# Group 5 of a recommendation tower: picked in the first and third chunk, gathered in the second and fourth

## The chip, the core and the metric

One core of one Trainium2 chip runs the whole program. The metric is the device time of one execution in microseconds (us); lower is better. TensorE (PE in the profile), VectorE (DVE), ScalarE (ACT) and GpSimd (POOL) run their own instruction streams and wait for each other by semaphores.

## What is computed

2048 samples have 40 ids each. Each id fetches a row of 32 numbers from its own table (1,000 to 125,000 rows). For each of the 780 pairs of fields a 32x32 matrix joins the two rows to one number, the 780 numbers go through a dense layer of width 16, a layer norm, and a small three-layer network.

```python
e = stack([tbl_f[ids[:, f]] for f in range(40)], axis=1)      # 2048 x 40 x 32
t = einsum('bpe,pef->bpf', e[:, idx_i], W)                    # 780 pairs, 32x32 each
p = einsum('bpf,bpf->bp', t, e[:, idx_j])
h = p @ dense_w + dense_b                                     # 16 wide
z = (h - mean) * rsqrt(var + 1e-3) * gamma + beta
h = concatenate([z, dense_ctx], axis=1)
y = relu(relu(h @ W_top1 + b_top1) @ W_top2 + b_top2) @ W_top3
```

## The kernel before

The batch is cut into four **chunks** of 512 samples. The 40 fields form ten **groups** of four (4 x 32 numbers fill the 128 partitions), and the 45 pairs of groups together with five diagonal steps make 50 **pairs** per chunk, numbered 0 to 49. The pairs are ordered by their higher group: group 5 is first used in pair 12, group 6 in pair 18, group 7 in pair 24, group 8 in pair 32, group 9 in pair 40.

A pair runs over three engines. TensorE makes `t = x W` in two halves (`products`, L651, matmuls L661 or, diagonal, L668), each into one of three slots of PSUM (`T_RING`). VectorE multiplies each half by the partner's columns into `u` (`multiply`, L518, two per pair). TensorE then sums `u` over the dense weights (`sums`, L678) one pair later. So the order on TensorE within pair p is: products of p, side work of p, sums of p-1. Products of a half wait for the multiply three halves earlier; sums wait for their own multiplies.

The columns of a group reach SBUF in one of two ways, chosen per chunk by `KINDS`:

- **Gathered (G).** GpSimd issues 16 indirect DMAs per group (L295), one after the other through all groups of all chunks, with 12 slots to run ahead. VectorE transposes the result (`cols`, L524) in the pair that `COLS_AT` names, and waits there until the 16 have landed. VectorE takes its instructions in order, so this wait holds every multiply behind it.
- **Picked (P).** The tables are small (up to 1,280 rows) and lie in SBUF, split in three bf16 parts. A **block** is a slab of 128 rows of the four tables. For each block a one-hot matrix `hot` (128x2048) is made either by VectorE in one instruction (L557) or by ScalarE in two (L383, L386); `by_vector` says which. TensorE then runs 12 bf16 matmuls per block (`pick`, L646) that add into the PSUM bank `side_ps`, and ScalarE copies the sum out (`cols_out`, L364). Groups 0, 1 and 3 have eight blocks, group 5 has ten. The one-hot ring holds four blocks: block n waits until block n-4 is used.

`side_ps` is one bank, shared in turn by the picked groups and by the steps of the small network of the chunk before (`MLP_PLACES`: pairs 3, 4 and 16 to 28). The order is written by hand. The picks for chunk c+1 stand in chunk c, in the pairs that `PICK_AT` names; VectorE makes its one-hot three pairs ahead (`VECTOR_LEAD`), ScalarE four (`HOT_LEAD`). Chunk 0's own picks stand ahead of the loop and in its pairs 1 to 11. In the last chunk no picks are left.

In the kernel before, group 5 is picked for chunks 0 and 1 and gathered for chunks 2 and 3. So chunk 0 carries 34 blocks for chunk 1, and chunks 1 and 2 carry 24 each.

```python
KINDS = ["PPGPGPGGGG"] * 2 + ["PPGPGGGGGG"] * (CHUNKS - 2)
```

Of the kernel before, what the change touches and what calls it, by code (L numbers as in the profile page):

```python
# [18 lines left out]
CHUNKS = BATCH // CB  # L19
# [3 lines left out]

KINDS = ["PPGPGPGGGG"] * 2 + ["PPGPGGGGGG"] * (CHUNKS - 2)
PICK_S = [s for s in range(GROUPS) if KINDS[0][s] == "P"]
GATHER_S = [s for s in range(GROUPS) if KINDS[-1][s] == "G"]
PICK_P = 128
# [5 lines left out]

PICKS = [(c, PICK_S.index(s)) for c in range(CHUNKS) for s in range(GROUPS) if KINDS[c][s] == "P"]
GATHERS = [(c, s) for c in range(CHUNKS) for s in range(GROUPS) if KINDS[c][s] == "G"]

# [43 lines left out]

TURN_AT = {(0, 4): 6}
for _c in range(1, CHUNKS):
    TURN_AT.update({(_c, 6): 16, (_c, 8): 26})
TURN_AT[1, 9] = 27
for _c, _s in GATHERS:
    if (_c, _s) in TURN_AT:
        COLS_AT[_c][TURN_AT[_c, _s]] = (_c, _s)
# [3 lines left out]
        COLS_AT[_c - 1][NP - 3] = (_c, _s)  # L93
    else:
        COLS_AT[_c][0] = (_c, _s)
PICK_AT = [{13 + n + n // 12: [(min(n // 8, 3), n - 8 * min(n // 8, 3))] for n in range(34)},
           {p: [(g, v)] for g, at in enumerate((6, 30, 40)) for v, p in enumerate([*range(at, at + 4), *range(at + 5, at + 9)])}]

OWN_PICKS = {1: [(2, 0), (2, 1), (2, 2)], 2: [(2, 3), (2, 4), (2, 5)], 3: [(2, 6), (2, 7)],
# [5 lines left out]

def picks_at(c, p):

    return PICK_AT[min(c, 1)].get(p, []) if c + 1 < CHUNKS else []

# [19 lines left out]

def by_vector(c, g, v):

    if c == 0:
        return g < 2 or v % 4 != 1
    return v % 4 == 0


def hots_made(c, g, v, vector):

    return sum(by_vector(*block) == vector for block in BLOCKS[:block_no(c, g, v) + 1])


def side_uses():

    out = [("pick", 0, 0)]
    for c in range(CHUNKS):
        for p in range(NP):
            if c == 0 and p in OWN_PICKS:
                out += [("pick", 0, g) for g, v in OWN_PICKS[p] if v == 0]  # L150
            if c > 0:
                out += [("mlp", c - 1, n) for n, places in enumerate(MLP_PLACES) if places[0] == p]
            out += [("pick", c + 1, g) for g, v in picks_at(c, p) if v == 0]
    return out
# [5 lines left out]
def tower(nc, ids, pick_ids, wide_scratch, pick_tables, iota, base_rows, dense_ctx, table, w_pairs, dense_w, dense_b, gamma, beta, center,  # L160
          average, w1, b1, w2, b2, w3, out):
    ctx = ExitStack()
    with ctx:
# [91 lines left out]
        def group_no(c, s):  # L255

            return PICKS.index((c, PICK_S.index(s))) + 1 if KINDS[c][s] == "P" else GATHERS.index((c, s)) + 1

        def group_ok(c, s):
            return pick_ok if KINDS[c][s] == "P" else cols_ok  # L260

# [94 lines left out]
        def _(act):  # L356
# [99 lines left out]
            for p in range(OWN_LEAD):  # L456
                for g, v in OWN_PICKS.get(p, []):
                    if not by_vector(0, g, v):
                        hots(0, g, v)
            for c in range(CHUNKS):  # L460
                for p in range(NP):
                    if c == 0:
                        for g, v in OWN_PICKS.get(p, []):
                            if v == PICK_V[g] - 1:
                                cols_out(0, g)
                        for g, v in OWN_PICKS.get(p + OWN_LEAD, []):
                            if not by_vector(0, g, v):
                                hots(0, g, v)
                        if p in SPLIT_AT:
                            for half in (0, 1):  # L470
                                (split_high if p == SPLIT_AT[0] else split_mid)(3, half)
                    if c > 0:
                        if p == 1:
                            act.wait_ge(small_in, 16 * len(small))
                            sums_out(c - 1)
                            load_dense(c - 1)
                        if p == Z_AT:
                            for j in range(BT):
                                norm_out(c - 1, j)
                        for n, places in enumerate(MLP_PLACES):  # L480
                            if p == places[-1]:
                                mlp_step(c - 1, n, side_ps[:, :])
                    for g, v in picks_at(c, p):
                        if v == PICK_V[g] - 1:
                            cols_out(c + 1, g)
                    for g, v in picks_at(c, p + HOT_LEAD):
                        if not by_vector(c + 1, g, v):
                            hots(c + 1, g, v)
# [389 lines left out]
```

## Time and profile before

| | |
|---|---|
| time, median of 3 runs | 595.58 us (595.48 to 596.01) |
| time of the profiled execution | 595.64 us |
| its span, first to last instruction | 593.8 us |
| mean granted TensorE clock | 0.994 |
| TensorE busy | 570.3 us (96%) |
| VectorE busy | 531.7 us (90%) |
| GpSimd busy | 402.7 us (68%) |
| ScalarE busy | 300.6 us (51%) |

Matmuls overlap, and their ends are modelled, so the share of TensorE says that it is seldom left alone, not that it is at its peak. GpSimd's busy time is that of its gathers; between two gathers it shows 0.3 us of issue time, from the first microseconds to 532 us, with no other wait. In the timelines, a name such as `t_ps<-x_cols,w_sb` is out<-in, and the number behind x counts instructions that are shown as one row; a float32 matmul of the program stands as two.

### The profile page before, as it was taken

Reading aid. Unit: us, or ns where it says so; the run is one execution under the profiler, and the core shown is the slowest. Engines: PE = TensorE matmul, PEld = TensorE weight load, DVE = VectorE, ACT = ScalarE, POOL = GpSimd, SP = SyncE. Lnnn points to the kernel's source line nnn. Section 1 sums busy time; section 2 is a strip of 40 time slices with the busy share of each in tenths; the row PEclk is TensorE's granted clock in tenths of the full one; section 3 lists DMA queues with packets and bytes.
Section 4 is the critical chain, followed back from the end, with each engine's and each line's share of the span. In section 5 each row is a group of like instructions: output and inputs, shape, how many; then the busy total and the mean of one; then the engine's idle time right before and its main releaser. Section 6 shows DMA issues by size and latency. Waiting matters only on the chain.

```text
span 593.8 us, 12452 instructions
## 1 busy us (share of the span) xinstructions
PE 570.3 (96%) x5335; PEld 163.7 (28%) x5335; DVE 531.7 (90%) x516; ACT 300.6 (51%) x222; POOL 402.7 (68%) x421
## 2 busy tenths in 40 slices
PE   2799998999999999999999999999999999999997
PEld 1232222222223322222222322222222222222223
DVE  6999997989999998799999988799999998799972
ACT  3563898899926930099935931089941101000012
POOL 6777777777777777777777777777777777760000
PEclk9998998999999999999999999999999999999999
DMA  8497211211011020102011020000000000000000
GB/s 234 129 233 219 49 22 43 50 15 49 14 51 17 14 50 15 14 15 50 14 49 17 16 51 14 14 15 14 14 14 17 14 14 14 15 13 0 1 1 1
DMA packets 19750, 23.80 MB, mean 40 GB/s; under 512 B 8800, under 2 KB 16432, under 8 KB 19440
## 3 DMA queue, kind: packets, MB, share of 16 engines
q1 hardware_dynamic: 6224, 16.00, 8.9%
q0 software_dynamic: 13344, 6.90, 8.0%
q8 instruction: 42, 0.69, 0.5%
q10 hardware_dynamic: 128, 0.11, 0.1%
q14 instruction: 12, 0.10, 0.0%
HBM read 23.03 MB, written 0.07 MB: 39 GB/s over the span
## 4 chain that ended last, share of the span: by engine, by line
PE 80%; ACT 7%; DVE 7%; issue 4%; DMA 1%; SPq 0%; DVEq 0%; ACTq 0%
PE t_ps L661 30%; PE h_ps L678 26%; PE side_ps L646 11%; DVE u L518 5%; PE side_ps L712 4%; PE t_ps L668 3%; ACT hot L383 3%; ACT hot L386 3%; PE side_ps L709 2%; DVE hot L557 1%; PE t_ps L787 1%; PE t_ps L646 1%; DMA iota_sb<-in_iota 1%; DVE parts L547 0%; DVE x_rows L542 0%
## 5 line engine op out<-in xcount | busy, mean ns | idle before, releaser
L518 DVE TENSOR_TENSOR u<-t_ps,x_cols 128x1024 f32<-128x1024 f32 x400 | 465.2, 1215 | 40.7 <-PE t_ps L661 35.3
L295 POOL DMA_INDIRECT x_rows<-in_table,index x416 | 401.8, 966 | 128.6 <-issue 126.2
L661 PE MATMUL t_ps<-x_cols,w_sb 32*128 32x512 f32 x1440 | 226.9, 641 | 2.6 <-DVE u L518 1.3
L678 PE MATMUL h_ps<-u,dw 128*16 128x512 f32 x1600 | 213.9, 597 | 0.2
L383 ACT ACTIVATE hot<-wide,iota_sb 128x2048 bf16<-128x2048 f16 x66 | 131.4, 1991 | 17.6 <-PE side_ps L646 15.8
L386 ACT ACTIVATE hot<-hot 128x2048 bf16<-128x2048 bf16 x66 | 126.1, 1911 | 2.1
L661 PEld LDWEIGHTS t_ps<-x_cols,w_sb 32*128 32x128 f32 x1440 | 71.4, 183 | 162.4 <-DVE u L518 80.8
L646 PE MATMUL side_ps<-hot,parts 128*32 128x512 bf16 x1296 | 90.3, 394 | 13.6 <-DVE hot L557 10.6
L678 PEld LDWEIGHTS h_ps<-u,dw 128*16 128x16 f32 x1600 | 38.4, 96 | 98.2 <-issue 62.5
L646 PEld LDWEIGHTS side_ps<-hot,parts 128*32 128x32 bf16 x1296 | 26.9, 97 | 101.0 <-issue 55.6
L426 ACT ACTIVATE hid<-side_ps,b_sb 128x512 f32<-128x512 f32 x6 | 4.1, 689 | 70.5 <-PE side_ps L712 70.5
L557 DVE TENSOR_SCALAR hot<-wide,iota_sb 128x2048 bf16<-128x2048 f16 x50 | 37.1, 764 | 0.4 <-PE side_ps L646 0.4
L395 ACT ACTIVATE h_sums<-h_ps,db 128x512 f32<-128x512 f32 x4 | 2.7, 687 | 65.9 <-PE h_ps L678 65.9
L424 ACT ACTIVATE hid<-side_ps,b_sb 128x512 f32<-128x512 f32 x12 | 8.3, 689 | 46.4 <-PE side_ps L709 46.4
L668 PE MATMUL t_ps<-x_cols,w_sb 32*32 32x512 f32 x640 | 25.8, 599 | 2.0 <-DVE u L518 2.0
L712 PE MATMUL side_ps<-hid,w_sb 128*128 128x512 f32 x48 | 27.0, 645 | 0.0
L364 ACT ACTIVATE x_cols<-side_ps 128x512 f32<-128x512 f32 x13 | 7.7, 593 | 32.7 <-PE side_ps L646 32.7
L524 DVE STREAM_TRANSPOSE x_cols<-x_rows 128x512 f32<-128x512 f32 x26 | 18.2, 701 | 0.0
L709 PE MATMUL side_ps<-z_cols,w_sb 32*128 32x512 f32 x24 | 12.5, 600 | 0.0
L712 PEld LDWEIGHTS side_ps<-hid,w_sb 128*128 128x128 f32 x48 | 7.1, 188 | 18.2 <-issue 18.2
L668 PEld LDWEIGHTS t_ps<-x_cols,w_sb 32*32 32x32 f32 x640 | 6.1, 103 | 20.6 <-DVE u L518 12.1
L413 ACT ACTIVATE z_cols<-ln_z,beta_sb,gamma_sb 16x128 f32<-16x128 f32 x12 | 5.9, 489 | 11.2 <-DVE ln_z L537 11.0
(53 smaller groups left out, 81.0 us busy)
## 6 DMA issues: line engine op xcount, KB each, us to landing
wide<-wide_scratch SPq DMA_DIRECT2D x14, 512.0 KB
x_rows<-in_table,index POOLq DMA_INDIRECT x416, 2.4
x_rows<-in_pick_tables SPq DMA_DIRECT2D x3, 512.0 KB, 5.3
dw<-in_dense_w SPq DMA_DIRECT2D x4, 336.0 KB, 11.5
w_sb<-in_w_pairs SPq DMA_DIRECT2D x1, 1216.0 KB, 20.2
w_sb<-in_w_pairs SPq DMA_DIRECT2D x1, 960.0 KB, 17.4
w_sb<-in_w_pairs SPq DMA_DIRECT2D x1, 704.0 KB, 12.0
x_rows<-in_pick_tables SPq DMA_DIRECT2D x1, 640.0 KB, 3.9
```

What stands on the lines that cost most here:

```text
L295: pool.indirect_dma_start(x_rows[:, ring_of(c, s), n, :], None, table, bass.IndirectOffsetOnAxis(ap=index[:, j, c, n:n + 1], axis=0),).the ...
L383: nc.scalar.activation(hot[:, n % HOT_RING, :, :], wide[:, pick_n % 2, :, :], ACT.Square, bias=iota_sb[:, 1, iota_of(g, v)]).then_inc(hot_ ...
L386: nc.scalar.activation(hot[:, n % HOT_RING, :, :], hot[:, n % HOT_RING, :, :], ACT.Relu, bias=1.0, scale=-1.0).then_inc(hot_act, 1)
L518: nc.vector.tensor_tensor(u[:, n % U_RING], t_ps[:, n % T_RING], x_cols[:, g:g + 1, :].to_broadcast([128, 2, CB]), ALU.mult).then_inc(u_ok, 1)
L524: nc.vector.transpose(x_cols[:, x_of(c, s), :], x_rows[:, ring_of(c, s), :, :].rearrange("p n e -> p (n e)"))\
L557: nc.vector.tensor_scalar(hot[:, n % HOT_RING, :, :], wide[:, pick_n % 2, :, :], iota_sb[:, 0, iota_of(g, v)], None, ALU.is_equal).then_in ...
L646: last = nc.tensor.matmul(pick_ps(c, g)[r * EMB:(r + 1) * EMB, :], parts[g][:, part, at:at + EMB], hot[:, n % HOT_RING, r, :], start=v == ...
L661: last = nc.tensor.matmul(t_ps[:, n % T_RING, i, :], w_sb[rows, at:at + ROW], x_cols[rows, x_of(c, a), :], start=True, stop=True)
L668: last = nc.tensor.matmul(t_ps[cols, n % T_RING, i, :], w_sb[rows, w + t * EMB:w + (t + 1) * EMB], x_cols[rows, x_of(c, b if half else a), ...
L678: last = nc.tensor.matmul(h_ps[32 * r:32 * r + DENSE, :], dw[:, 4 * p + r, :], u[:, n % U_RING, i, :], start=p == 0, stop=p == NP - 1)
L709: last = nc.tensor.matmul(ps, w1_sb[0:2 * DENSE, m * 128:(m + 1) * 128], z_cols[:, :], start=True, stop=True)
L712: last = nc.tensor.matmul(ps, w2_sb[:, k, m * 128:(m + 1) * 128], hid1[:, k, :], start=k == 0, stop=k == M1 - 1)
```

## The change

`KINDS` alternates, so group 5 is picked for chunks 0 and 2 and gathered for chunks 1 and 3. The number of picked blocks, gathers and matmuls over the whole program stays. Three tables follow.

- `PICK_AT` becomes one table per chunk. Chunk 0 now carries 24 blocks (for chunk 1), two in every three pairs from 13 to 47. Chunk 1 carries 34 blocks (for chunk 2): group 0 as before in pairs 6 to 14, then eight blocks in six pairs (29 to 34), eight in six (36 to 41) and ten in seven (43 to 49), so that seven pairs hold two blocks. Chunk 2 is as before.
- The transposes of chunk 1 move from pairs 5, 16, 21, 26, 27 to pairs 5, 9, 16, 21, 29, 37; those of chunk 2 lose the one in pair 9. GpSimd's list gets group 5 of chunk 1 as its ninth gathered group, so the groups behind it, up to group 4 of chunk 2, move back by one place.
- `by_vector`: of the blocks for chunk 2, VectorE makes every second one (groups 1, 3 and 5) instead of every fourth. With the 34 blocks this gives VectorE 15 one-hots in chunk 1 instead of 6, and 6 instead of 9 for chunk 1's blocks in chunk 0.

```diff
-KINDS = ["PPGPGPGGGG"] * 2 + ["PPGPGGGGGG"] * (CHUNKS - 2)
+KINDS = ["PPGPGPGGGG", "PPGPGGGGGG"] * (CHUNKS // 2)
...
-    TURN_AT.update({(_c, 6): 16, (_c, 8): 26})
-TURN_AT[1, 9] = 27
+    TURN_AT[_c, 6] = 16
+    if _c > 1:
+        TURN_AT[_c, 8] = 26
...
-PICK_AT = [{13 + n + n // 12: [(min(n // 8, 3), n - 8 * min(n // 8, 3))] for n in range(34)},
+PICK_AT = [{13 + 3 * n // 2: [(n // 8, n % 8)] for n in range(24)},
...
+            **{43 + n: [(3, v) for v in range(10) if 7 * v // 10 == n] for n in range(7)}},
...
-    return PICK_AT[min(c, 1)].get(p, []) if c + 1 < CHUNKS else []
+    return PICK_AT[c].get(p, []) if c + 1 < CHUNKS else []
...
+    if c == 2 and g > 0:
+        return v % 2 == 0
```

TensorE in chunk 0, from pair 13 on, before (L661 are the products, L646 a block, L678 the sums):

```order
L661 MATMUL t_ps<-x_cols,w_sb 128x512 x4
L646 MATMUL side_ps<-hot,parts 32x512 x12
L678 MATMUL h_ps<-u,dw 16x512 x4
L661 MATMUL t_ps<-x_cols,w_sb 128x512 x4
L646 MATMUL side_ps<-hot,parts 32x512 x12
L678 MATMUL h_ps<-u,dw 16x512 x4
L661 MATMUL t_ps<-x_cols,w_sb 128x512 x4
L646 MATMUL side_ps<-hot,parts 32x512 x12
L678 MATMUL h_ps<-u,dw 16x512 x4
```

And now (the same lines are L670, L655 and L687):

```order
L670 MATMUL t_ps<-x_cols,w_sb 128x512 x4
L655 MATMUL side_ps<-hot,parts 32x512 x12
L687 MATMUL h_ps<-u,dw 16x512 x4
L670 MATMUL t_ps<-x_cols,w_sb 128x512 x4
L655 MATMUL side_ps<-hot,parts 32x512 x12
L687 MATMUL h_ps<-u,dw 16x512 x4
L670 MATMUL t_ps<-x_cols,w_sb 128x512 x4
L687 MATMUL h_ps<-u,dw 16x512 x4
```

The third pair has lost its block.

TensorE in chunk 1, from the last step of the small network in pair 28 on (L686 before, L695 now), before:

```order
L686 MATMUL side_ps<-hid,w_sb 32x128 x8
L678 MATMUL h_ps<-u,dw 16x512 x4
L661 MATMUL t_ps<-x_cols,w_sb 128x512 x4
L678 MATMUL h_ps<-u,dw 16x512 x4
L661 MATMUL t_ps<-x_cols,w_sb 128x512 x4
L646 MATMUL side_ps<-hot,parts 32x512 x12
L678 MATMUL h_ps<-u,dw 16x512 x4
```

And now:

```order
L695 MATMUL side_ps<-hid,w_sb 32x128 x8
L687 MATMUL h_ps<-u,dw 16x512 x4
L670 MATMUL t_ps<-x_cols,w_sb 128x512 x4
L655 MATMUL side_ps<-hot,parts 32x512 x24
L687 MATMUL h_ps<-u,dw 16x512 x4
L670 MATMUL t_ps<-x_cols,w_sb 128x512 x4
L655 MATMUL side_ps<-hot,parts 32x512 x12
```

The first pick stands one pair earlier, and its pair holds two blocks.

VectorE in chunk 1, from the multiplies of pairs 9 to 16 on (L518 and L527 multiply, two per pair; L524 and L533 transpose; L557 and L566 one-hot), before:

```order
L518 TENSOR_TENSOR u<-t_ps,x_cols 128x1024 x16
L524 STREAM_TRANSPOSE x_cols<-x_rows 128x512
L518 TENSOR_TENSOR u<-t_ps,x_cols 128x1024 x10
L524 STREAM_TRANSPOSE x_cols<-x_rows 128x512
L518 TENSOR_TENSOR u<-t_ps,x_cols 128x1024 x10
L524 STREAM_TRANSPOSE x_cols<-x_rows 128x512
L518 TENSOR_TENSOR u<-t_ps,x_cols 128x1024 x2
L524 STREAM_TRANSPOSE x_cols<-x_rows 128x512
L557 TENSOR_SCALAR hot<-wide,iota_sb 128x2048
L518 TENSOR_TENSOR u<-t_ps,x_cols 128x1024 x10
```

And now:

```order
L527 TENSOR_TENSOR u<-t_ps,x_cols 128x1024 x2
L533 STREAM_TRANSPOSE x_cols<-x_rows 128x512
L527 TENSOR_TENSOR u<-t_ps,x_cols 128x1024 x14
L533 STREAM_TRANSPOSE x_cols<-x_rows 128x512
L527 TENSOR_TENSOR u<-t_ps,x_cols 128x1024 x10
L533 STREAM_TRANSPOSE x_cols<-x_rows 128x512
L527 TENSOR_TENSOR u<-t_ps,x_cols 128x1024 x10
L566 TENSOR_SCALAR hot<-wide,iota_sb 128x2048
L527 TENSOR_TENSOR u<-t_ps,x_cols 128x1024 x2
L566 TENSOR_SCALAR hot<-wide,iota_sb 128x2048
L527 TENSOR_TENSOR u<-t_ps,x_cols 128x1024 x4
```

A transpose stands in pair 9, those of pairs 26 and 27 are gone from there, and one-hots stand in pairs 26 and 27.

## Rows read from the trace of the kernel before

**Rows 1.** The page's first part: busy us (share) x instructions.

```profile
PE 570.3 (96%) x5335; PEld 163.7 (28%) x5335; DVE 531.7 (90%) x516; ACT 300.6 (51%) x222; POOL 402.7 (68%) x421
```

**Rows 2.** Busy time by stretch: chunk 0 from pair 13; chunk 1 from pair 29.

```profile
core 0: us, PE busy (x) PEld busy (x) DVE busy (x) ACT busy (x) POOL busy (x), PEclk, DMA share, GB/s
71.90:176.28 104.38, 101.38 (x1074) 28.39 (x1072) 94.24 (x88) 90.27 (x51) 79.39 (x83) 0.98 0.15 34
256.74:311.85 55.11, 55.11 (x578) 15.83 (x576) 51.47 (x47) 43.15 (x24) 41.70 (x45) 1.00 0.15 34
```

**Rows 3.** The page's groups: busy us, mean ns | idle before.

```profile
L518 DVE TENSOR_TENSOR u<-t_ps,x_cols 128x1024 f32<-128x1024 f32 x400 | 465.2, 1215 | 40.7 <-PE t_ps L661 35.3
...
L557 DVE TENSOR_SCALAR hot<-wide,iota_sb 128x2048 bf16<-128x2048 f16 x50 | 37.1, 764 | 0.4 <-PE side_ps L646 0.4
```

**Rows 4.** Timeline, PE, chunk 1: products of pairs 34 (no block) to 37.

```profile
268.78 1.30 PE L661 MATMUL t_ps<-x_cols,w_sb 32*128 32x512 f32 x8
...
271.05 1.31 PE L661 MATMUL t_ps<-x_cols,w_sb 32*128 32x512 f32 x8
...
273.91 1.14 PE L661 MATMUL t_ps<-x_cols,w_sb 32*128 32x512 f32 x8
...
276.60 1.14 PE L661 MATMUL t_ps<-x_cols,w_sb 32*128 32x512 f32 x8
```

**Rows 5.** Timeline, PE, chunk 0, pairs 8 (two blocks) and 9.

```profile
55.93 1.14 PE L661 MATMUL t_ps<-x_cols,w_sb 32*128 32x512 f32 x8
...
59.27 1.14 PE L661 MATMUL t_ps<-x_cols,w_sb 32*128 32x512 f32 x8
```

**Rows 6.** Timeline, PE, chunk 0, pair 21 and, last row, pair 30.

```profile
92.77 1.14 PE L661 MATMUL t_ps<-x_cols,w_sb 32*128 32x512 f32 x8
95.79 1.18 PE L646 MATMUL side_ps<-hot,parts 128*32 128x512 bf16 x12 [1.88 <-ACT x_cols L364]
...
98.60 1.59 PE L661 MATMUL t_ps<-x_cols,w_sb 32*128 32x512 f32 x8
...
122.58 0.83 PE L646 MATMUL side_ps<-hot,parts 128*32 128x512 bf16 x12 [1.12 <-ACT x_cols L364]
```

**Rows 7.** PE busy and granted clock (the number after the bracket) around pairs 21 and 30.

```profile
96.14:99.55 3.41, 3.41 (x24) 0.50 0.05 10
...
120.03:123.44 3.41, 2.29 (x28) 1.00 0.10 14
```

**Rows 8.** DVE's one-hots (tile hot) in two stretches: stretch, its length, busy us (x).

```profile
69.06:231.37 162.31, 7.68 (x10) 0.99 0.14 31
231.37:251.33 19.96, 0.00 (x0) 1.00 0.10 14
```

**Rows 9.** Timeline: last gather of the eleventh group; transpose in pair 21, chunk 1 (group 7).

```profile
230.11 0.95 POOL L295 DMA_INDIRECT x_rows<-in_table,index  x1 [0.30 <-issue]
...
234.50 0.70 DVE L524 STREAM_TRANSPOSE x_cols<-x_rows 128x512 f32<-128x512 f32 x1
```

**Rows 10.** The page's DMA issues: the gathers, and the median us from issue to landing.

```profile
x_rows<-in_table,index POOLq DMA_INDIRECT x416, 2.4
```

**Rows 11.** Timeline, PE, chunk 1: products of pairs 22 and 24.

```profile
234.17 1.14 PE L661 MATMUL t_ps<-x_cols,w_sb 32*128 32x512 f32 x8
...
240.38 1.14 PE L661 MATMUL t_ps<-x_cols,w_sb 32*128 32x512 f32 x8
```

**Rows 12.** Timeline, PE, chunk 2: products of pairs 10 (no block) and 12.

```profile
336.47 1.38 PE L661 MATMUL t_ps<-x_cols,w_sb 32*128 32x512 f32 x8
...
342.26 1.14 PE L661 MATMUL t_ps<-x_cols,w_sb 32*128 32x512 f32 x8
```

**Rows 13.** Timeline, chunk 2, pairs 28 and 29: ScalarE's copy; TensorE after its products.

```profile
392.60 0.26 ACT L430 ACTIVATE y_sb<-side_ps 128x128 f32<-128x128 f32 x1
...
392.62 1.05 PE L678 MATMUL h_ps<-u,dw 128*16 128x512 f32 x8
```

**Rows 14.** Timeline, PE: products of chunk 1's pair 29 and of chunk 2's pair 0.

```profile
255.32 1.54 PE L661 MATMUL t_ps<-x_cols,w_sb 32*128 32x512 f32 x8
...
310.47 1.52 PE L661 MATMUL t_ps<-x_cols,w_sb 32*128 32x512 f32 x8
```

More of the change, by code:

```diff
@@ L95 @@
         COLS_AT[_c][0] = (_c, _s)
-PICK_AT = [{13 + n + n // 12: [(min(n // 8, 3), n - 8 * min(n // 8, 3))] for n in range(34)},
+PICK_AT = [{13 + 3 * n // 2: [(n // 8, n % 8)] for n in range(24)},
+           {**{p: [(0, v)] for v, p in enumerate([*range(6, 10), *range(11, 15)])},
+            **{29 + n: [(1, v) for v in range(8) if 6 * v // 8 == n] for n in range(6)},
+            **{36 + n: [(2, v) for v in range(8) if 6 * v // 8 == n] for n in range(6)},
+            **{43 + n: [(3, v) for v in range(10) if 7 * v // 10 == n] for n in range(7)}},
            {p: [(g, v)] for g, at in enumerate((6, 30, 40)) for v, p in enumerate([*range(at, at + 4), *range(at + 5, at + 9)])}]
```

## The prediction

> **What bounds the kernel now.** The first part of the page says that TensorE is hardly ever free and VectorE nearly as full [rows 1]. The stretches say that this holds in each chunk; ScalarE is full only in chunk 0 from pair 13 on, 90.27 of 104.38 us [rows 2]. So I read the timeline of TensorE pair by pair, from one start of products to the next. It shows few kinds of pair. Between two blocks in neighbouring pairs lie 276.60 - 273.91 = 2.69 us, and there TensorE sets the pace. A pair without a block takes 271.05 - 268.78 = 2.27 us, two multiplies of VectorE, which sets the pace there [rows 3, 4]. A pair with two blocks takes 59.27 - 55.93 = 3.34 us [rows 5]. So a block alone in its pair costs 0.42 us, and a second one in the same pair 0.65: the first one hides partly under VectorE, the second hides under nothing. The first pair with a block after one without takes 273.91 - 271.05 = 2.86 us, and an empty pair plus two with blocks takes 276.60 - 268.78 = 7.82 us [rows 4].
>
> GpSimd sets the other clock. Its gathers run without a break, so the k-th group has its landing whatever the other engines do, and VectorE waits at the transpose if it gets there early. In the kernel before it never gets there early. The landing that matters now is that of the eleventh gathered group: its last gather was issued at 230.11 [rows 9], with 2.4 us to landing [rows 10], so it was there at about 232.5.
>
> **Part 1, chunk 0, pairs 13 to 49.** Before: 104.38 us for 34 blocks [rows 2]. Now twelve threes of two blocks and one empty pair, and pair 49: 12 x 7.82 + 2.27 = 96.1. Five transposes stand in these pairs, of about 0.63 us each (0.70 less the overlap). In the old full pairs VectorE had 0.4 us of slack for them; now two stand in empty pairs (15 and 21), each with a one-hot right behind, and I take 1.3 us for all five together (bounds 0 and 5 x 0.63 = 3.1). Sum 97.4, a gain of 7.0 us. Of it 10 x 0.42 = 4.2 is the ten blocks. The rest is mostly two stalls, both where one picked group follows the next in the very next pair and `side_ps` has to be copied out first: pair 21 takes 98.60 - 92.77 = 5.83 us instead of 2.69, with TensorE left alone for 1.88 us, and in pair 30 it is left alone for 1.12 [rows 6]. In the new table a pair stands free between the groups (24 and 36), and ScalarE has 0.75 of its two-instruction one-hots per block and 1.5 pairs for it, so both stalls go. The gain has the bounds 5.2 and 10.3 (the last with every block at 0.42, no restart and transposes free: 104.38 - 24 x 2.69 - 13 x 2.27 = 10.3).
>
> **Part 2, chunk 1, to pair 21.** The new transpose in pair 9 costs what it cost chunk 2: from pair 10 to pair 12 there 342.26 - 336.47 = 5.79 us [rows 12], against 273.91 - 268.78 = 5.13 where VectorE is on time [rows 4]; 0.66 us. The group gathered ninth has landed by then (eleventh at 232.5, less two groups of 20.2 is 192; its transpose comes near 195). So VectorE comes to group 7's transpose at 234.50 - 7.0 + 0.66 = 228.2 [rows 9]. But group 7 was the tenth to be gathered, and with group 5 put ahead of it, it is the eleventh. When does that land now? At 232.5, less what GpSimd gets back from VectorE's one-hots. Ten of them fall on eight groups of gathers that take 162.31 us; a group with none takes 19.96 [rows 8]. (162.31 - 8 x 19.96) / 10 = 0.26 us per one-hot, three fewer in chunk 0: 0.8 us, so 231.7. **VectorE waits 3.5 us there.**
>
> By the Trainium skill ("SBUF - State Buffer", section "Who interferes with whom") such a tensor_scalar in a two-port mode holds the port that it shares with GpSimd for its whole length; three fewer would then free up to 3 x 0.76 = 2.3 us, the landing would be 230.2 and the result below 1.5 us less. The row's 0.26 per one-hot speaks against it.
>
> TensorE does not lose the whole wait, since it works ahead by the products and sums of a pair. After the landing: 0.05 to wake, 0.63 transpose, 1.22 first multiply of pair 22, then the second half of pair 23's products 1.09, its layer step 1.06 and the sums 0.99: pair 24 starts 5.04 us after the landing, at 236.7. Before it was 240.38 [rows 11]; without the wait it would be 234.0. So 3.64 us of the gain are left, however much chunk 0 gave, if it gave over 4.3. The pairs 24 to 28 stay bound by TensorE (234.17 to 240.38 is 3.11 per pair), with the transposes of 26 and 27 hidden before and the two one-hots hidden now. The twelfth group lands at about 252, its transpose comes at 254; the thirteenth at 273, at 278. No further wait.
>
> **Part 3, chunk 1, pairs 29 to 49.** Before 310.47 - 255.32 = 55.15 us with 16 blocks [rows 14]. Now 26: 12 single pairs, 7 double, 2 empty: 12 x 2.69 + 7 x 3.34 + 2 x 2.27 = 60.2. On top comes what VectorE's 13 one-hots (0.66 each behind a multiply) and three transposes do locally, since TensorE can be ahead only by three half-products. (a) In pair 29 the bank is free 0.3 us late: ScalarE's copy of the last layer step ended at 392.86, and the pick could start at 392.62 [rows 13]. (b) Pairs 33, 34 and 40, 41 each have a single block and a one-hot, 2.93 us for VectorE; it enters the empty pair 0.48 us late, and empty pair plus double pair take 6.2 instead of 5.61, as in [rows 12]: 2 x 0.6. (c) Pair 37 has one-hot and transpose (3.57 us for VectorE against 2.69): 0.6. (d) The one-hot in pair 42 waits for a block of pair 43 to leave the ring of four: 0.4. Together 2.5 (bounds 0, and 4 if each costs half as much again): 62.7. **Loss 62.7 - 55.15 = 7.6 us.** ScalarE has four or five blocks of 3.9 us in seven pairs of 20 us, so it hides. Then 0.2 back, since the chunk now ends with VectorE on time.
>
> **Part 4, chunk 2.** The transpose leaves pair 9: 0.66 us back. Chunk 3 is the same; its gathers land 1.5 us later (nine more one-hots in chunk 1, three fewer in chunk 0), under some 6 us of slack.
>
> Sum: -3.6 + 7.6 - 0.2 - 0.7 = **+3.1 us**. The profiled execution took 595.64 us (median of runs 595.58, so no correction): **598.7 us**, 0.5% slower.
>
> **Rivals.**
>
> The clock falls. The wait leaves TensorE alone for about 1.5 us (pair 23's first half ends at 232.1, the second can start at 233.6). After the 1.88 us of pair 21 the granted clock was 0.50, which is 1.2 GHz, for 3.41 us; after the 1.12 us of pair 30 it stayed at 1.00 [rows 6, 7]. 1.5 lies between. A fall costs half of 3.41: 1.7 us, 600.4. The Trainium skill ("TensorE: Matmul & The Clock Gate", section "What's actually happening") has the clock go to 1.2 GHz after idleness, which the row of pair 21 bears out.
>
> The gathers are in time: the landing comes by 228.2, or chunk 0 gives less than 4.3 us. Then -7.0 + 7.6 - 0.2 = +0.4: 596.0, no change. Against it stand 3.5 us of GpSimd time that nothing frees.
>
> Faster: the gathers land in time and chunk 0 gives more than 7.4 + 1.2 = 8.6 us, which is where it decides. With 8.8 it would be 594.2, with all 10.3 it would be 592.7. For it speaks that half of VectorE's time in full pairs is slack; against it that both its parts are needed.
>
> Packing costs more: the bank's handover stalls at 28/29, 35/36 and 42/43 as it did in pairs 21 and 30, at 1.1 us or more each: 602 and up. Against it: a free pair stands before the last two, and ScalarE is done with its one-hots by then.
>
> **How the numbers follow.** The forecast 598.7 gets 0.50 (its own range 597.3 to 600.0), the fall of the clock 0.27, dearer packing 0.09, gathers in time 0.08, faster 0.06. A measurement of this kernel tells about 0.2%, 1.2 us, from no change. Slower by more than that, over 596.8: 0.50 + 0.27 + 0.09 = 0.86; within: 0.08; faster: 0.06. The range 597.0 to 601.2 holds the forecast, the fall of the clock and the skill's 597.2.
>
> **What would show it.** A wait of VectorE's transpose for a gather at about 228 to 232 in chunk 1, pair 21; chunk 0 from pair 13 in 97.4 us without the stalls; pair 24 of chunk 1 at 236.7; pairs 29 to 49 in 62.7; chunk 2 shorter by 0.7. A transpose there that finds its rows landed would break part 2; 60 us or less for the packed pairs would break part 3.

## The result and the profile after

The changed kernel takes 601.45 us in the median of seven runs (598.26 to 602.18), the kernel before 595.91 in seven (593.57 to 597.70). The ratio is 1.0081 with a 95% interval of 1.0063 to 1.0099: slower, by 3.8 to 5.9 us. The forecast was 598.7, in a range of 597.0 to 601.2. The median lies 0.25 us above the range, the ratio of 1.0081 inside it (595.91 x 1.0081 = 600.7).

The seven times lie in two groups: 598.26, 598.62 and 599.41 with mean granted clocks of 0.994 to 1.000, and 601.45, 601.79, 601.89 and 602.18 with 0.990 or 0.991. The profiled execution is the one of 602.18, its span 600.3 us.

TensorE on its page, against [rows 1]:

```profile
PE 577.6 (96%) x5335; PEld 167.1 (28%) x5335; DVE 534.8 (89%) x522; ACT 278.9 (46%) x210; POOL 404.6 (67%) x421
```

The six one-hots that moved from ScalarE to VectorE are there: 522 instructions against 516, and 210 against 222. The busy shares say nothing of where 6.5 us of span came from. The stretches do (chunk 0 from pair 13, then chunk 1 from pair 29; columns as in [rows 2]):

```profile
71.66:168.61 96.95, 96.95 (x954) 27.70 (x952) 91.40 (x86) 63.52 (x36) 73.49 (x77) 1.00 0.14 31
255.63:318.97 63.34, 63.16 (x700) 19.13 (x704) 57.99 (x57) 44.52 (x26) 48.41 (x50) 1.00 0.17 39
```

Chunk 0's tail fell from 104.38 to 96.95 us, ScalarE's part in it from 90.27 to 63.52. The packed pairs of chunk 1 grew from 55.11 to 63.34. Between them stands the wait. VectorE's timeline there:

```profile
224.96 2.36 DVE L527 TENSOR_TENSOR u<-t_ps,x_cols 128x1024 f32<-128x1024 f32 x2 [0.75 <-PE t_ps L670]
231.68 0.71 DVE L533 STREAM_TRANSPOSE x_cols<-x_rows 128x512 f32<-128x512 f32 x1 [4.37 <-DMA x_rows<-in_table,index]
232.32 4.59 DVE L527 TENSOR_TENSOR u<-t_ps,x_cols 128x1024 f32<-128x1024 f32 x4
```

The transpose of group 7, which found its rows landed in [rows 9], now waits 4.37 us for them. It starts at 231.68 (the landing was forecast for 231.7). TensorE, timeline from the products of pair 22 to those of pair 24, and below it the granted clock in two stretches:

```profile
226.89 1.14 PE L670 MATMUL t_ps<-x_cols,w_sb 32*128 32x512 f32 x8
227.96 1.12 PE L721 MATMUL side_ps<-hid,w_sb 128*128 128x512 f32 x2
229.01 1.05 PE L687 MATMUL h_ps<-u,dw 128*16 128x512 f32 x8
230.00 1.13 PE L670 MATMUL t_ps<-x_cols,w_sb 32*128 32x512 f32 x4
233.56 2.08 PE L670 MATMUL t_ps<-x_cols,w_sb 32*128 32x512 f32 x4 [2.43 <-DVE u L527]
235.56 2.08 PE L721 MATMUL side_ps<-hid,w_sb 128*128 128x512 f32 x2
237.57 1.91 PE L687 MATMUL h_ps<-u,dw 128*16 128x512 f32 x8
239.41 1.25 PE L670 MATMUL t_ps<-x_cols,w_sb 32*128 32x512 f32 x8
```

```profile
232.86:239.69 6.83, 6.13 (x18) 0.50 0.07 12
239.69:245.00 5.31, 5.31 (x32) 1.00 0.11 15
```

Half of pair 23's products start, then TensorE is left alone for 2.43 us, and then each step takes twice its time: a layer step 2.08 us instead of 1.12. The granted clock is 0.50, 1.2 GHz, for 6.83 us. Pair 24 starts at 239.41; at the full clock it was forecast for 236.7.

The account, from one start of products to the next in both profiled executions: ahead of pair 13 -0.25; chunk 0 from pair 13 -7.21; chunk 1 to pair 24 +6.49; pairs 24 to 28 +0.11; pairs 29 to 49 +8.18; chunk 2 -0.86. Sum +6.46, against 600.3 - 593.8 = 6.5.

### The profile page after: what moved, and what is told of

It reads as the page before. It is cut to its first block, busy times and chain, and to the rows that moved or that the text cites. A ratio compares the mean times of both kernels' runs of the same rounds, so it can differ in the third digit from the quotient of the medians.

```text
span 600.3 us, 12447 instructions
## 1 busy us (share of the span) xinstructions
PE 577.6 (96%) x5335; PEld 167.1 (28%) x5335; DVE 534.8 (89%) x522; ACT 278.9 (46%) x210; POOL 404.6 (67%) x421
## 4 chain that ended last, share of the span: by engine, by line
PE 52%; POOL 29%; issue 12%; DVE 5%; ACT 1%; DMA 1%; DVEq 0%; SPq 0%
POOL x_rows L304 29%; PE t_ps L670 19%; PE h_ps L687 17%; PE side_ps L655 6%; DVE u L527 4%; PE side_ps L721 4%; PE t_ps L677 2%; PE t_ps L796 1%; PE side_ps L718 1%; DMA x_rows<-in_table,index 0%; DMA base<-in_base_rows 0%; ACT hot L395 0%; ACT hot L392 0%; PE t_ps L786 0%; PE side_ps L695 0%
## 5 line engine op out<-in xcount | busy, mean ns | idle before, releaser
L527 DVE TENSOR_TENSOR u<-t_ps,x_cols 128x1024 f32<-128x1024 f32 x400 | 464.4, 1215 | 39.1 <-PE t_ps L670 36.1
L670 PE MATMUL t_ps<-x_cols,w_sb 32*128 32x512 f32 x1440 | 231.9, 641 | 5.0 <-DVE u L527 3.7
L687 PE MATMUL h_ps<-u,dw 128*16 128x512 f32 x1600 | 214.5, 599 | 0.2
L392 ACT ACTIVATE hot<-wide,iota_sb 128x2048 bf16<-128x2048 f16 x60 | 119.6, 1994 | 32.3 <-PE side_ps L655 31.6
L670 PEld LDWEIGHTS t_ps<-x_cols,w_sb 32*128 32x128 f32 x1440 | 73.9, 184 | 167.0 <-issue 85.6
L395 ACT ACTIVATE hot<-hot 128x2048 bf16<-128x2048 bf16 x60 | 114.7, 1911 | 1.9
L655 PE MATMUL side_ps<-hot,parts 128*32 128x512 bf16 x1296 | 88.7, 394 | 10.5 <-DVE hot L566 10.3
L687 PEld LDWEIGHTS h_ps<-u,dw 128*16 128x16 f32 x1600 | 37.8, 96 | 102.3 <-issue 62.2
L655 PEld LDWEIGHTS side_ps<-hot,parts 128*32 128x32 bf16 x1296 | 27.9, 98 | 93.3 <-issue 52.3
L566 DVE TENSOR_SCALAR hot<-wide,iota_sb 128x2048 bf16<-128x2048 f16 x56 | 41.5, 761 | 1.2 <-PE side_ps L655 1.2
L677 PE MATMUL t_ps<-x_cols,w_sb 32*32 32x512 f32 x640 | 27.1, 600 | 2.0 <-DVE u L527 2.0
L533 DVE STREAM_TRANSPOSE x_cols<-x_rows 128x512 f32<-128x512 f32 x26 | 18.3, 702 | 4.4 <-DMA x_rows<-in_table,index 4.4
```

The lines of the kernel that those rows point to most:

```text
L392: nc.scalar.activation(hot[:, n % HOT_RING, :, :], wide[:, pick_n % 2, :, :], ACT.Square, bias=iota_sb[:, 1, iota_of(g, v)]).then_inc(hot_ ...
L395: nc.scalar.activation(hot[:, n % HOT_RING, :, :], hot[:, n % HOT_RING, :, :], ACT.Relu, bias=1.0, scale=-1.0).then_inc(hot_act, 1)
L527: nc.vector.tensor_tensor(u[:, n % U_RING], t_ps[:, n % T_RING], x_cols[:, g:g + 1, :].to_broadcast([128, 2, CB]), ALU.mult).then_inc(u_ok, 1)
L533: nc.vector.transpose(x_cols[:, x_of(c, s), :], x_rows[:, ring_of(c, s), :, :].rearrange("p n e -> p (n e)"))\
L566: nc.vector.tensor_scalar(hot[:, n % HOT_RING, :, :], wide[:, pick_n % 2, :, :], iota_sb[:, 0, iota_of(g, v)], None, ALU.is_equal).then_in ...
L655: last = nc.tensor.matmul(pick_ps(c, g)[r * EMB:(r + 1) * EMB, :], parts[g][:, part, at:at + EMB], hot[:, n % HOT_RING, r, :], start=v == ...
```

## The experiments

Theory: the wait for the eleventh group takes back most of chunk 0's gain, a fall of the clock behind it takes the rest in some runs, and the packed pairs then cost over 7 us. Rivals: the wait is covered, the clock has nothing to do with it, the handover of the bank costs by itself. The kernel before was timed again beside them, with medians of 595.60 (for the first four below), 596.07 (for the next three and the fillers in the kernel with free pairs) and 596.82 (for the rest); each ratio is against the runs beside it.

### Without the gathers of group 5 in chunk 1

```diff
             for c, s in GATHERS:
+                if (c, s) == (1, 5):
+                    continue
...
+                times = sum((cc, s) in GATHERS and (cc, s) != (1, 5) for cc in range(c % 2, c + 1, 2))
+                if times > 0:
+                    dve.wait_ge(gathered[c % 2][GATHER_S.index(s)], 16 * TURNS * times)
```

> The changed kernel without the 16 gathers of group 5 in chunk 1; its transpose takes what lies in the buffer, so chunk 1's result is another. Everything behind it in GpSimd's list comes about 20 us earlier, group 7 at about 212 us. Theory (the wait for group 7 eats chunk 0's gain, and the clock falls behind it): no wait at 227 us, granted clock 1.00 there, pair 24 of chunk 1 at about 233.1 instead of 239.4, and the time near 596.3, the same as the kernel before, since chunk 0's 7.4 us and the packed pairs' 8.2 us then cancel. Rival (the wait is covered, the packed pairs alone make the kernel slower): 600 or more.

596.69 us (595.41 to 598.05, ten runs), ratio 1.0017 (1.0000 to 1.0034). VectorE's timeline at the same transpose:

```profile
227.24 2.36 DVE L529 TENSOR_TENSOR u<-t_ps,x_cols 128x1024 f32<-128x1024 f32 x2 [0.75 <-PE t_ps L673]
229.51 0.70 DVE L536 STREAM_TRANSPOSE x_cols<-x_rows 128x512 f32<-128x512 f32 x1
```

No wait, and a granted clock of 1.00 there. Pair 24 starts at 235.39, not at the expected 233.1, since this execution reached pair 13 of chunk 0 2.3 us later, behind two other falls of the clock (3.41 us each, at 30.50 and 50.98). With the wait gone, the gain of chunk 0 and the price of the packed pairs cancel to within 2 us. The rival's 600 is out: the wait was not covered.

### The transpose one pair later

```diff
+TURN_AT[1, 7] = 22
```

> The changed kernel with the transpose of chunk 1's group 7 one pair later, in pair 22; nothing else moves, and the group is first used in pair 24. Theory: VectorE comes to it at about 230.5, the rows land at 231.7, so it waits 1.2 us instead of 4.4, TensorE is not left alone for more than about 0.3 us, the clock stays at 1.00, pair 24 starts at about 233.5 and the time is 596.5. Rival (only moving GpSimd's landing helps, since VectorE then stalls one pair later by the same amount): 600 to 602.

597.34 us (595.87 to 598.58, ten runs), ratio 1.0028 (1.0010 to 1.0046): 4.1 us below the change. Its timeline, VectorE and TensorE:

```profile
230.76 0.71 DVE L535 STREAM_TRANSPOSE x_cols<-x_rows 128x512 f32<-128x512 f32 x1
```

```profile
230.23 1.14 PE L672 MATMUL t_ps<-x_cols,w_sb 32*128 32x512 f32 x8
231.30 1.13 PE L723 MATMUL side_ps<-hid,w_sb 128*128 128x512 f32 x2
232.36 1.05 PE L689 MATMUL h_ps<-u,dw 128*16 128x512 f32 x8
233.34 1.14 PE L672 MATMUL t_ps<-x_cols,w_sb 32*128 32x512 f32 x8
```

TensorE goes on without a gap, pair 24 starts at 233.34 (expected 233.5). The 1.2 us that VectorE was expected to wait did not come: the last gather of the group was issued at 228.36 in this execution, at 229.34 in that of the change. One number in a table gives back nearly all of the wait. The result is 0.8 us above the expected 596.5.

### Filling TensorE's idle time

```diff
+                    if (c, p) == (1, 23):
+                        n = half_no(c, p, 0) - 1
+                        pe.wait_ge(u_ok, n - T_RING + 1)
+                        for _ in range(10):
+                            nc.tensor.matmul(t_ps[:, n % T_RING, 0, :], parts[0][:, 0, 0:128], parts[0][:, 0, 0:CB],
+                                             start=True, stop=True)
                     products(c, p, 0)
```

> The changed kernel with ten idle bf16 matmuls (2.2 us together) on TensorE ahead of the products of pair 23 in chunk 1, in a PSUM slot that is free, at a place where TensorE sits idle for 2.43 us; VectorE's wait for the gather stays. Theory (idleness lets the clock fall, which costs 2.7 us in the slow group of runs): clock 1.00, pair 24 at 236.7, 599.4 in the profiled run and no run of 601.5 or more. Rival (the clock has nothing to do with it, the spread has another cause): 601.5 to 604 and a clock of 0.50 behind the wait.

598.89 us (597.95 to 599.88, ten runs), ratio 1.0047 (1.0032 to 1.0062). The fillers are line L745; ahead of them is VectorE's transpose, below them the clock of the stretch:

```profile
230.69 0.71 DVE L533 STREAM_TRANSPOSE x_cols<-x_rows 128x512 f32<-128x512 f32 x1 [1.93 <-DMA x_rows<-in_table,index]
```

```profile
231.69 2.10 PE L745 MATMUL t_ps<-parts 128*128 128x512 bf16 x9 [0.16 <-issue]
233.72 1.14 PE L670 MATMUL t_ps<-x_cols,w_sb 32*128 32x512 f32 x8
...
236.83 1.14 PE L670 MATMUL t_ps<-x_cols,w_sb 32*128 32x512 f32 x8
```

```profile
229.00:240.00 11.00, 10.84 (x67) 1.00 0.08 12
```

TensorE is not idle and the clock stays at 1.00. The trace alone does not settle it: VectorE came 1.5 us later than in the profile of the change and the rows landed 1.0 us earlier, so it waited 1.93 us and not 4.37, and most of TensorE's gap would have been gone without fillers (an estimate from these rows). That pair 24 starts at 236.83, near the forecast without a fall (236.7), is luck: the multiply that TensorE waits for was done by 230.69 + 0.63 + 1.22 = 232.5, and the fillers held it until 233.72, about 1.2 us. The ten runs settle it: none is above 599.88 us and no clock is below 0.993, where four of the seven runs of the change had 601.45 or more and 0.991 or less. So the fall follows the idleness, and it is what separates the two groups of the change.

### The kernel before with free pairs between picked groups

```diff
-TURN_AT[1, 9] = 27
+TURN_AT[1, 9] = 28
...
-PICK_AT = [{13 + n + n // 12: [(min(n // 8, 3), n - 8 * min(n // 8, 3))] for n in range(34)},
+PICK_AT = [{13 + n + min(n // 8, 3): [(min(n // 8, 3), n - 8 * min(n // 8, 3))] for n in range(34)},
```

> The kernel before with its 34 blocks of chunk 0 kept, but a pair left free between picked groups (21, 30, 39 instead of 25 and 38), the last block in pair 49, and the transpose of chunk 1's group 9 in pair 28 instead of 27, since it lands at 252.7. Theory (chunk 0's stalls are handovers of the one PSUM bank between groups in neighbouring pairs): pairs 21 and 30 take 2.3 us, chunk 0 from pair 13 shrinks from 104.4 to about 100.5 us, and the time is near 592. Rival (ScalarE is too slow for 34 blocks in 37 pairs whatever the order, 26 blocks of 3.9 us are 101 us): chunk 0 does not shrink by over 1 us and the time stays at 595.

592.13 us (591.38 to 593.73, five runs), ratio 0.9935 (0.9910 to 0.9960): faster than both. Pair 21, now the free one, takes 97.22 - 94.89 = 2.33 us instead of 5.83, and its block moves on to pair 22:

```profile
94.89 1.36 PE L661 MATMUL t_ps<-x_cols,w_sb 32*128 32x512 f32 x8
96.18 1.11 PE L678 MATMUL h_ps<-u,dw 128*16 128x512 f32 x8
97.22 1.29 PE L661 MATMUL t_ps<-x_cols,w_sb 32*128 32x512 f32 x8
```

Chunk 0 from pair 13 takes 100.7 us instead of 104.4, with the same 34 blocks and ScalarE's same load. The stalls were half of chunk 0's gain and needed no move of group 5.

### A quarter of the one-hots on VectorE in the packed pairs

On the changed kernel with the transpose in pair 22:

```diff
-    if c == 2 and g > 0:
-        return v % 2 == 0
```

> The kernel with the transpose in pair 22 (597.3), and VectorE makes every fourth one-hot of chunk 2's blocks again, not every second. Theory (the packed pairs can be fed only with half of the one-hots on VectorE): ScalarE has six blocks of 3.9 us, 23.5, for seven pairs of 20 us, and seven, 27.4, for the last seven; the pairs 29 to 49 grow from 63.3 to about 75 us, and the time is 606 to 611. Rival (VectorE's 13 one-hots are what the packed pairs lose by): 595 to 596.

602.65 us (601.74 and 603.57), ratio 1.0109 (1.0084 to 1.0135). Neither expectation met it. Pairs 29 to 49 took 68.8 us, not 75. Of the 5.5 us more than in the change, 1.0 stands in pair 36 and 4.7 in pair 43; TensorE at pair 43, whose products start at 292.12:

```profile
292.12 1.53 PE L670 MATMUL t_ps<-x_cols,w_sb 32*128 32x512 f32 x8
296.61 1.90 PE L655 MATMUL side_ps<-hot,parts 128*32 128x512 bf16 x16 [2.96 <-ACT x_cols L373]
```

The releaser is ScalarE's copy of the bank, not a one-hot. I had taken ScalarE's rate over seven pairs as the limit; it begins its one-hots early and lags less than that. It works without a break from 260.97 to the copy at 295.97, and what bites is the copy behind them. A part of pair 43's loss is the clock again, at 0.50 for 6.83 us from 295.69 on.

### No free pair between the packed groups

Again with the transpose in pair 22:

```diff
-            **{29 + n: [(1, v) for v in range(8) if 6 * v // 8 == n] for n in range(6)},
-            **{36 + n: [(2, v) for v in range(8) if 6 * v // 8 == n] for n in range(6)},
+            **{29 + n: [(1, v) for v in range(8) if 7 * v // 8 == n] for n in range(7)},
+            **{36 + n: [(2, v) for v in range(8) if 7 * v // 8 == n] for n in range(7)},
```

> The kernel with the transpose in pair 22 (597.3), and the packed groups 1 and 3 spread over seven pairs each (29 to 35, 36 to 42), so five pairs are double instead of seven and none is free between groups. Theory of the prediction (handover of the bank between neighbouring pairs stalls only where ScalarE is behind with one-hots, as in chunk 0 before; here it is not): no stall at 36 and 43, two seconds in a pair less at 0.65 - 0.42, and fewer local losses of VectorE in the empty pairs: 595.5 to 597. Rival (the handover itself costs 1.1 us or more): 599 or more.

601.32 us (599.88 to 602.71, four runs), ratio 1.0095 (1.0073 to 1.0117). My theory fell: TensorE was left alone for 2.19 us at pair 36 and 2.57 at pair 43 (there the clock fell to 0.50 for 3.41 us), with ScalarE making half of the one-hots. TensorE's row in pair 36, then ScalarE's timeline, which shows what it did instead of the copy:

```profile
271.91 1.48 PE L657 MATMUL side_ps<-hot,parts 128*32 128x512 bf16 x24 [2.19 <-ACT x_cols L375]
```

```profile
267.43 2.00 ACT L394 ACTIVATE hot<-wide,iota_sb 128x2048 bf16<-128x2048 f16 x1 [1.38 <-PE side_ps L657]
269.46 1.91 ACT L397 ACTIVATE hot<-hot 128x2048 bf16<-128x2048 bf16 x1
271.28 0.58 ACT L375 ACTIVATE x_cols<-side_ps 128x512 f32<-128x512 f32 x1
```

ScalarE was idle for 1.38 us until the block of pair 35 was used. That freed a place in the one-hot ring and at the same moment finished the group. In ScalarE's program the one-hot for pair 38 stands in turn 34 (four pairs ahead) and the copy in turn 35, so the one-hot's 3.9 us came first, and the copy came 3.9 us late. A third theory followed: it is the order of copy and one-hot, with or without a backlog.

### The kernel before, half of chunk 0's one-hots on VectorE

```diff
-TURN_AT[1, 9] = 27
+TURN_AT[1, 9] = 28
...
+    if c == 1:
+        return v % 2 == 0
     return v % 4 == 0
```

> The kernel before with its own places for the 34 blocks of chunk 0, but VectorE makes every second of their one-hots instead of every fourth (17 instead of 9), and the transpose of chunk 1's group 9 is in pair 28. Theory (the stalls at pairs 21 and 30 are ScalarE's backlog, which delays its copy of the bank): ScalarE's load falls from 25 to 17 blocks, both stalls go, chunk 0 from pair 13 falls from 104.4 to about 100.5 us, 592. Rival (the handover in neighbouring pairs stalls by itself): 595 or more, with pair 21 still over 4 us.

593.60 us (592.79 to 594.13, four runs), ratio 0.9956 (0.9939 to 0.9974), 1.6 us above the expected 592; chunk 0 from pair 13 takes 101.1 us. Pair 21 takes 96.58 - 93.89 = 2.69 us, with a block in it and the bank handed over in neighbouring pairs:

```profile
93.89 1.14 PE L663 MATMUL t_ps<-x_cols,w_sb 32*128 32x512 f32 x8
94.96 0.83 PE L648 MATMUL side_ps<-hot,parts 128*32 128x512 bf16 x12
95.62 1.03 PE L680 MATMUL h_ps<-u,dw 128*16 128x512 f32 x8
96.58 1.16 PE L663 MATMUL t_ps<-x_cols,w_sb 32*128 32x512 f32 x8
```

So the handover does not stall by itself. This run alone does not tell load from order, since it also turned the one-hot ahead of the copy over to VectorE.

### Only the order: ScalarE's lead at three pairs

Twice the same edit, first on the kernel without free pairs:

```diff
-HOT_LEAD = 4
+HOT_LEAD = 3
```

> The kernel with no free pairs between the packed groups (601.3), and ScalarE makes its one-hots three pairs ahead, not four. Theory (in pair 35 the bank's copy stands in ScalarE's program behind the one-hot for pair 38, which can start only when the block of pair 35 is used and takes 3.9 us; a lead of three puts the copy first): the stalls of 2.2 and 2.6 us at pairs 36 and 43 go, pairs 29 to 49 take 62 to 63 us, and the time is 595.5 to 597. Rival (the handover itself is slow, or ScalarE is simply behind): 600 or more.

593.84 us (593.48 to 597.15, five runs), ratio 0.9963 (0.9937 to 0.9989), 7.5 us below the same kernel with a lead of four and lower than I expected. The two profiled executions lie 598.0 - 592.0 = 6.0 us apart, all of it in pairs 29 to 49, which take 60.8 us instead of 67.1: 2.6 us in pair 36, and 4.0 in pair 43 with the fall of the clock that no longer follows. ScalarE:

```profile
267.43 0.60 ACT L375 ACTIVATE x_cols<-side_ps 128x512 f32<-128x512 f32 x1 [1.38 <-PE side_ps L657]
267.93 1.99 ACT L394 ACTIVATE hot<-wide,iota_sb 128x2048 bf16<-128x2048 f16 x1
```

At the same 267.43 the copy now goes first, and pair 36 takes 3.38 us instead of 6.02, the price of a double pair. The order alone made that stall. Then on the kernel before (with the transpose in pair 28):

> The kernel before with ScalarE's lead at three pairs and the transpose of chunk 1's group 9 in pair 28. If the order of copy and one-hot alone makes the stalls of chunk 0 (5.83 us in pair 21), they go and the time is 592 to 593. If ScalarE's load alone makes them (three blocks of four, 11.8 us for four pairs of 10.8), with less lead they stay or grow: 595.5 or more. With both, pair 21 falls to about 3 to 4 us and the time lies at 593.5 to 595.

594.75 us (593.37 to 595.66, ten runs), ratio 0.9968 (0.9954 to 0.9982), between the two as expected for both causes together:

```profile
91.36 0.83 PE L646 MATMUL side_ps<-hot,parts 128*32 128x512 bf16 x12 [0.40 <-ACT hot L386]
...
92.98 1.14 PE L661 MATMUL t_ps<-x_cols,w_sb 32*128 32x512 f32 x8
95.68 0.83 PE L646 MATMUL side_ps<-hot,parts 128*32 128x512 bf16 x12 [1.56 <-ACT x_cols L364]
...
97.30 1.14 PE L661 MATMUL t_ps<-x_cols,w_sb 32*128 32x512 f32 x8
```

Pair 21 falls from 5.83 to 97.30 - 92.98 = 4.32 us but keeps 1.56 us of idleness, and pair 20 now waits for a one-hot and grows from 2.69 to 3.16. Most of the 1.5 us is that no fall of the clock followed this time: from the block to the next products it took 98.60 - 95.79 = 2.81 us before [rows 6] and 97.30 - 95.68 = 1.62 now, 1.2 us less. So at pair 21 the edit did little, and it does not separate order from load there. One one-hot less stands ahead of the copy, but ScalarE also begins one later, after 4.77 us of idleness, and then works without a break from 67.69 to the copy at 95.04, late enough to hold up pair 20. At pair 30 the order was the cause: ScalarE had been idle for 1.65 us two one-hots earlier, its copy stood behind them, and with a lead of three the pair takes 2.69 us instead of 3.88.

### Fillers in the kernel with free pairs

```diff
+FILL = {(0, 1): 8, (0, 6): 6}
...
+                    if (c, p) in FILL:
+                        n = half_no(c, p, 0) - 1
+                        if n >= T_RING:
+                            pe.wait_ge(u_ok, n - T_RING + 1)
+                        for _ in range(FILL[c, p]):
+                            nc.tensor.matmul(t_ps[:, n % T_RING, 0, :], parts[0][:, 0, 0:128], parts[0][:, 0, 0:CB],
+                                             start=True, stop=True)
```

> The kernel before with free pairs between groups (592.1), and eight idle matmuls ahead of the products of pair 1 and six ahead of pair 6 in chunk 0, where TensorE sits idle for 2.0 and 1.3 us. Theory (each idle stretch lets the clock fall in some runs, for 3.4 or 6.8 us, and this makes the runs differ by 2 to 4 us): clock 1.00 from pair 0 on, the runs lie within 1 us, and the time is about 590. Rival (the clock falls for another reason, or the fillers delay the products): 592 or more with the same spread.

592.54 us (591.93 to 592.89, four runs), ratio 0.9942 (0.9925 to 0.9958). The clock was 1.000 in all four runs and they lie within 1 us, as expected, but the time did not fall below 592.13, let alone to the expected 590. A part of the gain had run into the next gather; VectorE in chunk 1, pair 28:

```profile
252.63 0.71 DVE L525 STREAM_TRANSPOSE x_cols<-x_rows 128x512 f32<-128x512 f32 x1 [0.99 <-DMA x_rows<-in_table,index]
```

Moving that transpose to pair 37 (`TURN_AT[1, 9] = 37`) takes the wait away:

> The kernel with free pairs and fillers (592.5), and the transpose of chunk 1's group 9 in pair 37 instead of 28. In the trace of the former TensorE stood idle for 0.71 us at 253.8 us, behind a transpose whose rows had not landed. Theory: that wait goes, the transpose costs under 0.5 us in pair 37, and the time is 591.5, with a clock of 1.00 in all runs. Rival (pair 37, with one-hot and transpose together, costs as much as the wait): 592.5 again.

591.33 us (590.61 to 591.62, five runs), ratio 0.9912 (0.9894 to 0.9929), the fastest version found. 0.9% below the kernel before, with group 5 where it was.

## Why the prediction was right, and where it was not

**Chunk 0 (part 1).** 7.0 us forecast; 7.21 between the starts of products, 7.43 between the first multiplies. Both stalls went. That they are stalls of the copy was right; that a free pair cures them is shown by the kernel with free pairs. Why they arise was only half seen: the stall of pair 30 comes from the order of copy and one-hot in ScalarE's program; for that of pair 21 it stays open how much is the order and how much ScalarE's load.

**The wait (part 2).** The cause was right, and the transpose started at 231.68. That the landing was met to 0.1 us is partly luck. The last gather of the eleventh group was issued 0.77 us earlier than before (229.34 against 230.11), but 0.28 us of that stood there at the first gather of the program, and in the run with fillers the same tables landed 1.0 us earlier still. The wait was 4.37 us instead of 3.5, since VectorE arrived earlier than forecast (227.3 against 228.2): chunk 1 began 7.46 us earlier, not 7.0, and up to pair 22 it lost 0.2 us, not 0.66. Of the 5.04 us from landing to pair 24, the first 1.9 held (233.56 - 231.68); the rest was overtaken by the clock.

**The clock.** This is the step that failed. Among the rivals the fall got a price of 1.7 us, worked out as "A fall costs half of 3.41", and in "How the numbers follow" a chance of 0.27. In the profiled run TensorE ran at 1.2 GHz for 6.83 us, twice as long as in the row that the price came from, and the three steps to pair 24 took 239.41 - 233.56 = 5.85 us instead of 1.09 + 1.06 + 0.99 = 3.14: 2.7 us. The idleness was 2.43 us, not 1.5. Only this one of the four slower runs has a trace; that the fall made the other three slow is read from their clocks (0.990 and 0.991) and from the runs with fillers. The case with the fall, 598.7 + 2.7 = 601.4 by the same sum, is the median. The three runs from 598.26 to 599.41 lie around the forecast 598.7, in part by luck: without the 2.7 us the profiled execution is 6.46 - 2.7 = 3.8 us longer than before, where 3.1 was forecast, and the packed pairs are 0.6 of the difference.

The Trainium skill ("TensorE: Matmul & The Clock Gate", section "What's actually happening") has the clock go to 1.2 GHz after idleness; the fall behind the gap of 2.43 us agrees.

**The packed pairs (part 3).** 7.6 us forecast for pairs 29 to 49, 8.18 found (63.33 against 55.15). TensorE's timeline at the second empty pair and the double pair behind it:

```profile
293.42 1.24 PE L670 MATMUL t_ps<-x_cols,w_sb 32*128 32x512 f32 x8
...
295.63 1.95 PE L670 MATMUL t_ps<-x_cols,w_sb 32*128 32x512 f32 x8
...
299.78 1.69 PE L670 MATMUL t_ps<-x_cols,w_sb 32*128 32x512 f32 x8
```

299.78 - 293.42 = 6.36 us, forecast 6.2, and 6.36 again in pairs 35 and 36. The copy of the last layer step held pair 29 by 0.22 us (forecast 0.3), pair 39 took 3.91 (3.94). The one-hot in pair 42 waited 0.86 us for the ring.

**Chunk 2 (part 4).** 0.7 back; 0.86 found, the 0.2 of part 3's end among it.

**The rivals.** Gathers in time: the run without group 5's gathers gave 596.69 where 596.0 was said. The rival's second condition, that chunk 0 gives less than 4.3 us, does not lead there: by the same sum it gives -4.3 + 7.6 - 0.2 = +3.1 us or more. It did not occur. Dearer packing: not in the changed kernel, where the free pairs did what they are for; without them the loss was real (601.32), though its cause was another than a busy ScalarE. Faster: no sign.

## What to carry to other kernels

An engine that works through its list without a break (here GpSimd's gathers) is a clock of its own: work saved ahead of it is kept only up to its next landing, so compute each consumer's place against the landing before anything is moved, and move the consumer too. Where an in-order engine has both a long preparation and a short release of a shared buffer, put the release first in its program; four pairs of lead instead of three cost 6.0 us between two profiled executions, the fall of the clock behind a stall included. Where the engine has no slack, as ahead of pair 21, a shorter lead gained little. And an idle gap of TensorE is to be priced with the slow stretch that may follow it, or filled with idle matmuls.

## What the hardware showed that was not expected

The same idle gap of 1.25 to 1.3 us in chunk 0, pair 6, was followed by half the clock for 6.82 us in one run and by no fall in another. The clock around it, in the kernel with free pairs, in the one with the transpose at 22, and with fillers:

```profile
48.24:55.06 6.82, 6.82 (x52) 0.50 0.51 124
```

```profile
48.30:55.10 6.80, 6.80 (x102) 1.00 0.47 108
```

```profile
48.24:55.06 6.82, 6.82 (x104) 1.00 0.96 273
```

The kernel before itself spread over 593.6 to 597.9 us, and the mean clocks of the variants' runs step between 0.99 and 1.00. With the two longest gaps of chunk 0's loop filled (none over 1 us is left in the loop), all nine runs of the two filler kernels had a mean clock of 1.000 and the five of the last one lay within 1.0 us. VectorE's one-hots make GpSimd's gathers longer, each by far less than its own 0.76 us. The kernel with half of chunk 0's one-hots on VectorE tries this, in the same eight groups as [rows 8], which took 162.31 us with ten one-hots:

```profile
67.61:231.23 163.62, 13.81 (x18) 1.00 0.13 31
```

Eight one-hots more cost 1.3 us, 0.16 each; 0.76 each would be 6.1. With seven of them the groups took 160.98 to 161.77 us (the change, and the runs at 597.34, 601.32 and 593.84), so the forecast's 0.26 is within what one execution differs from the next.
